# x plus attention stored into out, and the recurrence's output added to it by an accumulating DMA

**Profile.** How to read it: one execution, slowest core, us unless ns; L and a number is a source line. 1 busy time by engine, 2 the same in 40 slices (tenths; PEclk the granted TensorE clock), 3 DMA queues, 4 the chain that set the end, 5 groups by cost and what they waited for, 6 DMA issues and landing times. The chain is left out here.

```text
span 5920.7 us, 245837 instructions
## 1 busy us (share of the span) xinstructions
PE 5770.8 (97%) x97543; PEld 4951.8 (84%) x97543; DVE 4346.4 (73%) x9391; ACT 3443.0 (58%) x6194; POOL 4165.2 (70%) x3630
## 2 busy tenths in 40 slices
PE   7999999999999999999999999999999999899987
PEld 6888888888888888888888888888888888788776
DVE  6888888888888888888888888888888888333333
ACT  4555555655565556555555655555655555455554
POOL 6888888888888888888888888888888888200000
PEclk9999999999999999999999999999999999999999
DMA  2333333333333333333333333333333333699998
GB/s 79 107 101 108 99 107 99 107 102 104 105 101 107 99 107 100 108 100 106 100 107 99 107 100 106 104 102 107 100 107 100 108 99 102 245 414 415 403 369 325
DMA packets 435639, 838.50 MB, mean 142 GB/s; under 512 B 23954, under 2 KB 225666, under 8 KB 435586
## 3 DMA queue, kind: packets, MB, share of 16 engines
q1 hardware_dynamic: 435586, 837.77, 42.2%
HBM read 420.21 MB, written 308.28 MB: 123 GB/s over the span
## 5 line engine op out<-in xcount | busy, mean ns | idle before, releaser
L294 POOL TENSOR_TENSOR lg<-lg,mx 113x784 f32<-113x784 f32 x1024 | 1736.1, 1695 | 862.7 <-DVE mx L604 862.7
L585 DVE TENSOR_TENSOR lg<-s_bank,bias 113x784 f32<-113x784 f32 x1024 | 997.1, 974 | 909.5 <-PE s_bank L379 909.5
L470 ACT ACTIVATE pT<-p_bank 98x784 f32<-98x784 f32 x1024 | 844.2, 824 | 848.9 <-PE p_bank L363 848.9
L395 PE MATMUL p_bank<-va,pT 98*64 98x34 f32 (+1 forms) x32768 | 1146.8, 221 | 3.4 <-ACT pT L470 3.4
L395 PEld LDWEIGHTS p_bank<-va,pT 98*64 98x64 f32 (+1 forms) x32768 | 1031.4, 130 | 141.5 <-ACT pT L470 4.7
L482 ACT ACTIVATE oT<-p_bank 128x196 f32<-128x196 f32 x1024 | 523.5, 511 | 1052.4 <-PE p_bank L408 1052.4
L604 DVE TENSOR_REDUCE mx<-lg 113x16 f32<-113x784 f32 x1024 | 981.1, 958 | 0.1
L363 PE MATMUL p_bank<-identity,lg 113*98 113x113 f32 x8192 | 964.7, 260 | 12.6 <-DVE on L597 11.1
L363 PEld LDWEIGHTS p_bank<-identity,lg 113*98 113x98 f32 x8192 | 822.0, 128 | 36.4 <-issue 12.1
L264 POOL TENSOR_TENSOR rs<-st,minus_half 112x14 f32<-112x14 f32 x260 | 674.1, 2593 | 20.4
L379 PEld LDWEIGHTS s_bank<-kB,qT 32*49 32x49 f32 x32768 | 384.7, 118 | 357.7 <-issue 284.8
(11 more groups left out here) (105 smaller groups left out, 8977.3 us busy)
## 6 DMA issues: line engine op xcount, KB each, us to landing
xr<-x_rec SPq DMA_DIRECT2D x102, 2048.0 KB, 15.8
x_rec<-rec SPq DMA_DIRECT2D x256, 784.0 KB, 4.6
va<-vv SPq DMA_DIRECT2D x1024, 104.1 KB
xs<-in_x SPq DMA_DIRECT2D x256, 392.0 KB, 5.0
rec<-in_x SPq DMA_DIRECT2D x256, 392.0 KB, 3.9
out<-yo SPq DMA_DIRECT2D x98, 1024.0 KB, 11.3
bias_runs<-in_rel_bias SPq DMA_DIRECT2D x14, 18.6 KB
wq_in<-in_w_q SPq DMA_DIRECT2D x1, 64.0 KB
```

The source lines that it names most:

```text
L294: nc.gpsimd.tensor_tensor(lv, lv, mx[d % 2][:, :, None].to_broadcast([QR, NH * GP, N]), ALU.subtract).then_inc(shifted, 1)
L395: mm = nc.tensor.matmul(p_bank[64 * i:64 * i + rows, 0, (g * HP + j) * 2 * VC:(g * HP + j + 1) * 2 * VC], pT[d % 2][:, col:col + rows], va ...
L470: nc.scalar.activation(pT[d % 2][:, :].rearrange("p (w n) -> p w n", n=N), p_bank[0:N2, :, :].rearrange("p g (w n) -> p (g w) n", n=64)[:, ...
L585: nc.vector.tensor_tensor(lg[d][:, :, :, :], s_bank[0:QR, :, 0:GP * N2].rearrange("p j (g e) -> p j g e", g=GP), bias[:, :, None, :].to_br ...
```

**Starting point.**

- median of 3 runs: 5923.6 us
- the profiled execution: 5922.46 us, span 5920.7 us
- mean granted TensorE clock: 0.997
- busy over the span: PE 97%, PE weight load 84%, VectorE 73%, ScalarE 58%, GpSimd 70%
- DMA: 838.50 MB moved, one hardware queue, 42.2% of 16 engines' span
- HBM: 420.21 MB read, 308.28 MB written
- L925, the addition into `yo`: 392 times, 262.3 us busy, 689 ns each; VectorE idle before it 526.0 us, 383.0 us of that ended by the DMA out<-yo

**Computes.**

```python
x = x + window_attention(layernorm(x))      # 7x7 windows, 8 heads, @ w_o + b_o
t = x.reshape(16, 12544, 128)
Wx = layernorm(t) @ W.T                     # then batch norm over all tokens, gamma, beta
def step(yt, wx_t):                         # a scan over the 12544 tokens of an image
    yt = sigmoid(wx_t + yt @ V.T)
    return yt, yt
out = t + scan(step, 0, Wx)
```

**Change tried.** Phase A keeps x2 and u in buffers and DRAM arrays of their own, and stores x2 a second time, into out. Phase B loads u alone. VectorE copies the turned y into `yo`, and GpSimd issues the store with `accum_op=ALU.add`, which adds `yo` to what out holds. Loads into `xr` now wait for TensorE alone. For a repeated pass, out is first restored from the stored x2.

```diff
@@ -204,8 +210,8 @@
                 if exists(s - 1):
 
                     if exists(s - 3):
-                        sp.wait_ge(rec_out[1 - par], 16 * nth(half, par, -3))
-                    sp.dma_start(rec[1 - par][:, :, 0:C], at_strip(x, s - 1)).then_inc(x_kept[1 - par], 16)
+                        sp.wait_ge(rec_out[1 - par], 48 * nth(half, par, -3))
+                    sp.dma_start(x2[1 - par][:, :, :], at_strip(x, s - 1)).then_inc(x_kept[1 - par], 16)
                 if exists(s + 1):
 
                     sp.wait_ge(evac["v"], 2 * (s + 2))
@@ -216,11 +222,13 @@
                 if exists(s - 2):
 
                     sp.wait_ge(evac["u"], 2 * (s - 1))
-                    sp.dma_start(at_strip(x1_rec, s - 2), rec[par][:, :, :]).then_inc(rec_out[par], 16)
+                    sp.dma_start(at_strip(x2_all, s - 2), x2[par][:, :, :]).then_inc(rec_out[par], 16)
+                    sp.dma_start(at_strip(u_all, s - 2), u[par][:, :, :]).then_inc(rec_out[par], 16)
+                    sp.dma_start(at_strip(out_strips, s - 2), x2[par][:, :, :]).then_inc(rec_out[par], 16)
 
             bodies(sp, body)
             for i in range(2):
-                sp.wait_ge(rec_out[i], 16 * (NS // 2))
+                sp.wait_ge(rec_out[i], 48 * (NS // 2))
 
         @block.gpsimd
         def _(pool):
@@ -616,14 +624,17 @@
 NMADE = 9
 
 
-def phase_b(nc, NS, SEGS, x1_rec, ffn_vT, gamma, beta, out, identity, minus_half, acc1, acc2):
+def phase_b(nc, NS, SEGS, x2_all, u_all, ffn_vT, gamma, beta, out, identity, minus_half, acc1, acc2):
     COLS = 128 * NG
     HALVES = 2
     HC = COLS // HALVES
     CHUNKS = HALF // CS
     WCH = WARM // CS
     TOKENS = float(NS * ST)
-    recs = x1_rec.rearrange("s p t c -> (s p t) c").rearrange("(g p u) c -> p g u c", g=NG, u=HALF)
+    us = u_all.rearrange("s p t c -> (s p t) c").rearrange("(g p u) c -> p g u c", g=NG, u=HALF)
+    again_rows = 4 * ST // PW
+    x2_rows = x2_all.rearrange("s (r p) t c -> (s r) (p t c)", r=again_rows)
+    out_rows = out.rearrange("(s r p t) c -> (s r) (p t c)", s=NS, r=again_rows, t=WS)
     outs = out.rearrange("(g p u) c -> p g u c", g=NG, u=HALF)
     with ExitStack() as ctx:
         def sb(name, shape, dt=F32):
@@ -654,7 +665,7 @@
         c_col = sb("c_col", [C, 1])
         v_a = sb("v_a", [C, C])
         v_aT = sb("v_aT", [C, C])
-        xr = [sb(f"xr{i}", [128, NG, CS, REC]) for i in range(4)]
+        xr = [sb(f"xr{i}", [128, NG, CS, C]) for i in range(4)]
         y = sb("y", [C, 2 * CS, COLS])
         yo = [sb(f"yo{i}", [128, NG, CS, C]) for i in range(2)]
         ends = sb("ends", [C, COLS])
@@ -762,24 +775,16 @@
                         b = (k4 + d) % 4
 
                         starts = isinstance(q, int) and q + d < 4
-                        if ps.warm or (isinstance(ps.p, int) and starts):
-                            at_least(sp, z_psum, HALVES * CS * (ps.base + (0 if starts else q + d - 3)))
-                        else:
-                            sp.wait_ge(yo_ready, CS * (ps.tail_base + (0 if starts else q + d - 3)))
+                        at_least(sp, z_psum, HALVES * CS * (ps.base + (0 if starts else q + d - 3)))
                         sp.dma_start(xr[b][:, :, :, :],
-                                     recs[:, :, bass.ds(CS * (ps.offset + q + d), CS), :]).then_inc(x_in[b], 16)
-                if has(ps, q - 1) and not ps.warm:
-                    par = (k4 - 1) % 2
-                    sp.wait_ge(yo_ready, CS * (ps.tail_base + q))
-                    sp.dma_start(outs[:, :, bass.ds(CS * (q - 1), CS), :], yo[par][:, :, :, :]).then_inc(out_done[par], 16)
+                                     us[:, :, bass.ds(CS * (ps.offset + q + d), CS), :]).then_inc(x_in[b], 16)
 
             def one_pass(ps):
+                if not (ps.warm or isinstance(ps.p, int)):
+
+                    sp.wait_ge(pass_written, 2 * ps.p)
+                    sp.dma_start(out_rows, x2_rows).then_inc(restored, 16)
                 bodies(sp, ps, body)
-                if not ps.warm:
-                    for par in range(2):
-
-                        sp.wait_ge(out_done[par], 16 * (ps.p + 1) * (CHUNKS // 2))
-                        sp.sem_inc(pass_written, 1)
 
             passes(sp, one_pass)
 
@@ -799,7 +804,7 @@
             def turn_in(k4, k, h):
 
                 for i in range(2):
-                    nc.tensor.matmul(z_bank[h][k % 2][:, 128 * i:128 * i + 128], xr[k4][:, 2 * h + i, k, C:REC],
+                    nc.tensor.matmul(z_bank[h][k % 2][:, 128 * i:128 * i + 128], xr[k4][:, 2 * h + i, k, :],
                                      identity[:, :], is_transpose=True, start=(i == 0), stop=False, skip_group_check=True)
 
             def body(ps, q, k4):
@@ -868,6 +873,26 @@
             nc.gpsimd.tensor_scalar(w_ve[:, :], var[:, :], BN_EPS, None, ALU.add).then_inc(w_ve_ready, 1)
             pool.wait_ge(w_ve_ready, 1)
             nc.gpsimd.tensor_tensor(w_rs[:, :], w_ve[:, :], minus_half[:, 0, 0:1], ALU.pow).then_inc(prep, 1)
+
+            def body(ps, q, k4):
+                if has(ps, q - 1) and not ps.warm:
+                    par = (k4 - 1) % 2
+                    pool.wait_ge(yo_ready, CS * (ps.tail_base + q))
+                    pool.sem_inc(adding, 1)
+                    nc.gpsimd.dma_start(outs[:, :, bass.ds(CS * (q - 1), CS), :], yo[par][:, :, :, :],
+                                        accum_op=ALU.add).then_inc(out_done[par], 16)
+
+            def one_pass(ps):
+                if not (ps.warm or isinstance(ps.p, int)):
+                    pool.wait_ge(restored, 16 * ps.p)
+                bodies(pool, ps, body)
+                if not ps.warm:
+                    for par in range(2):
+
+                        pool.wait_ge(out_done[par], 16 * (ps.p + 1) * (CHUNKS // 2))
+                        pool.sem_inc(pass_written, 1)
+
+            passes(pool, one_pass)
 
         @block.vector
         def _(dve):
@@ -922,9 +947,8 @@
                     if k == 1 and not (isinstance(q, int) and q < 2 and isinstance(ps.p, int) and ps.p == 0):
                         stores = ps.stores(chunk % 2, before if isinstance(before, int) else after(q, 0)) - 1
                         dve.wait_ge(out_done[chunk % 2], 16 * stores)
-                    nc.vector.tensor_tensor(yo[chunk % 2][:, :, (k - 1) % CS, :],
-                                            yT_bank[use][:, :].rearrange("p (g c) -> p g c", c=C),
-                                            xr[chunk][:, :, (k - 1) % CS, 0:C], ALU.add).then_inc(yo_ready, 1)
+                    nc.vector.tensor_copy(yo[chunk % 2][:, :, (k - 1) % CS, :],
+                                          yT_bank[use][:, :].rearrange("p (g c) -> p g c", c=C)).then_inc(yo_ready, 1)
 
             def one_pass(ps):
                 bodies(dve, ps, body)
```

The other places that read or write the record (the statistics, the second layer norm, the sums for the batch norm) take x2 or u in its stead, for example:

```diff
-                    nc.vector.tensor_tensor(rec[par][:, lo:hi, 0:C], src, rec[par][:, lo:hi, 0:C],
+                    nc.vector.tensor_tensor(x2[par][:, lo:hi, :], src, x2[par][:, lo:hi, :],
                                             ALU.add).then_inc(evac["o"], 1)
```

More of the change, by code:

```diff
@@ L69, in sb @@
             return ctx.enter_context(nc.sbuf_tensor(name, shape, dt))
+        x2_all, u_all = [x1_rec.rearrange("s p t c -> (s p t c)")[i * NS * ST * C:(i + 1) * NS * ST * C]
+                         .rearrange("(s p t c) -> s p t c", p=PW, t=WS, c=C) for i in range(2)]
         identity = sb("identity", [128, 128])
@@ L74, in build, with phase_a @@
         acc2 = sb("acc2", [PW, WS, C])
-        phase_a(nc, NS, x, w_q, w_k, w_v, w_o, b_o, rel_bias, ffn_wT, ident, x1_rec, identity, minus_half, acc1, acc2)
-        phase_b(nc, NS, 2 * NS // images, x1_rec, ffn_vT, gamma, beta, out, identity, minus_half, acc1, acc2)
-def phase_a(nc, NS, x, w_q, w_k, w_v, w_o, b_o, rel_bias, ffn_wT, ident, x1_rec, identity, minus_half, acc1, acc2):
+        phase_a(nc, NS, x, w_q, w_k, w_v, w_o, b_o, rel_bias, ffn_wT, ident, x2_all, u_all, out, identity, minus_half, acc1, acc2)
+        phase_b(nc, NS, 2 * NS // images, x2_all, u_all, ffn_vT, gamma, beta, out, identity, minus_half, acc1, acc2)
+def phase_a(nc, NS, x, w_q, w_k, w_v, w_o, b_o, rel_bias, ffn_wT, ident, x2_all, u_all, out, identity, minus_half, acc1, acc2):
     with ExitStack() as ctx:
@@ L99, in phase_a @@
         xs = [sb(f"xs{i}", [PW, WS, C]) for i in range(2)]
-        rec = [sb(f"rec{i}", [PW, WS, REC]) for i in range(2)]
+        x2 = [sb(f"x2_{i}", [PW, WS, C]) for i in range(2)]
+        u = [sb(f"u_{i}", [PW, WS, C]) for i in range(2)]
         bn = [sb(f"bn{i}", [PW, 2, WS, 6]) for i in range(2)]
@@ L153, in phase_a @@
         acc2_done = sem("acc2_done")
+        out_strips = out.rearrange("(s p t) c -> s p t c", p=PW, t=WS)
         def exists(strip):
@@ L272, in body @@
                         at_least(pool, acc1_done, s - 3)
-                        nc.gpsimd.tensor_tensor(acc1[:, :, :], acc1[:, :, :], rec[1 - par][:, :, C:REC],
```

(13 more changed lines are left out.)

**Outcome.** The edit cost 4.4% of the run time.

The changed kernel takes 6184.78 us (median of 4 runs, 6172.6 to 6196.12) against 5924.11 us for the kernel before (4 runs on the same chip): ratio 1.0441, 95% interval 1.0417 to 1.0465. The prediction was 5960 us with a range up to 6150, so the side was right, for a reason that it did not give, and the size far off. The profiled execution took 6172.6 us with a span of 6170.9 us.

What follows compares the result with a forecast made beforehand. The prediction took the tensor engine to bound the attention part and DMA the recurrence. To 5923.6 us it added 2 (extra store), 34 (recurrence) and 3 (last accumulate), rounded to 5960 us, range 5842 to 6150.

Steps and rivals of the forecast that it cites:

- the side: Whole kernel: slower by over 0.2%, chance 0.58, against 0.33 for faster by over 0.2% and 0.09 for within 0.2%.
- one more store of 392 KB a strip hides behind the attention: Attention part, 256 strips: the extra store hides behind a tensor engine 99% busy; 0 to 5 us allowed.
- 34 us to be lost in the recurrence: Recurrence, 98 chunks: an accumulate 5% to 10% above twice a plain store loses 0.35 us a chunk.
- The accumulate's price: Recurrence's store: twice a plain store, plus something for the addition and for descriptors made in software by GpSimd.
- TensorE's floor: Recurrence: 1.74 us a step between waits, 6.96 us a chunk, 682 us in all, set by the tensor engine.
- the 87 us that less traffic could have given back: Recurrence: the most to be won from less traffic, from about 770 us down to the tensor engine's 682 us.
- The condition that the store must not land much later: Recurrence, two yo buffers: landing much later than 11.3 us would make the vector engine wait longer than 383 us.
- kept the HBM traffic the same: Recurrence: the accumulate also reads out, so a chunk still has 2 MB read and 1 MB written.
- The chunk in phase B: Recurrence, four steps: about 8.2 us after the change for 7.85 us before, with DMA as the bound.
- The end: End of the kernel: the last accumulate adds some 3 us.
- The prediction's other side: Recurrence: accumulate costs no more than a plain store, 5.1 us a chunk, 5842 us in all; faster had chance 0.33.
- Its sum, 2 + 34 + 3: Whole kernel: 2 us for attention's extra store, 34 us for the recurrence, 3 us for the last accumulate.

**Why the prediction failed.**

**Main cause, which the prediction set at nothing.** It said that one more store of 392 KB a strip hides behind the attention, as the DMA engines are a third busy and TensorE is 99% busy, and allowed 0 to 5 us. Phase A became 262 us longer, 1.02 us for each of 256 strips, and that is the whole loss of the kernel (span 250 us longer). The share of busy time was the wrong thing to read. The reload of x into the buffer waits until all stores of that buffer have landed, and it was on the edge before: in the strip looked at it was issued 5.07 us after the store and, with a median of 3.9 us on its way, landed about 0.1 us before VectorE added b_o. With three stores it waited for the third, 5.0 us on its way, and went out 6.22 us after the first. VectorE then waited 0.36 us a strip, and, which cost more, started its addition behind a GpSimd subtraction instead of ahead of it, so that the addition took 1.96 us for 1.12. TensorE, 99% busy, had no time to spare: from 200 to 5000 us its wait for VectorE's scaling of a later block grew from 7.6 to 211.3 us, 0.9 us a strip.

**The side came out by luck.** "Slower" rested on 34 us to be lost in the recurrence, which in fact became 16 us shorter; all that was lost, and more, came from the term allowed 0 to 5 us. With the loss of phase A taken away and the accumulate kept, the kernel was 23 us faster than before, where the prediction expected it some 37 us slower.

The runs bear out the main cause. With all transfers and buffers of the changed kernel kept, but the two stores of x plus attention issued as soon as it is there, some 3 us earlier, the addition was back at 1.08 us, TensorE's wait for that scaling at 1.1 us in all, and the kernel at 5900.25 us, 23 us below the kernel before (ratio 0.9967, interval 0.9956 to 0.9977). With the extra store alone put into the kernel before, it took 6238.97 us: VectorE waited 1.25 us a strip for the reload. With no DMA touched, but the addition moved 0.86 us of work later on VectorE, it took 1.83 us in place of 1.12, and the kernel 6030.82 us. So neither the 20% of extra bytes nor the split of the record into two buffers is the cause; the time at which the reload lands is, and behind it the order in which VectorE and GpSimd start.

The Trainium skill, "SBUF — State Buffer", section "Who interferes with whom", says that a VectorE instruction with two SBUF inputs contends with a GpSimd instruction that reads SBUF, that the shared port pair is an exclusive lock, and that the order of issue decides which of the two blocks. The trace agrees: in one strip of the kernel before, the addition (both inputs in SBUF) started 0.16 us ahead and the subtraction took 2.28 us in place of 1.50; after, the subtraction was ahead by 0.27 us, and the addition took 2.18 us and ended 0.95 us after it.

**The accumulate's price: the size was right, its reason is not shown.** The prediction estimated twice a plain store and something more. Measured: 5.8 us of all 16 engines for 1024 KB, against 2.8 us for the plain store of the same bytes, 2.1 times. With the plain store in its place, which leaves x plus attention out of the result, the recurrence ran from first to last write of its output in 679.7 us, the 682 us that the prediction had named as TensorE's floor, against 760.3 us with the accumulate: the 81 us between them, nearly all of the 87 us that less traffic could have given back, go to the accumulate, be it by its time on the engines or by its landing (10.9 us against 4.6) with only two output buffers, which no run tells apart. The condition that the store must not land much later held: 10.9 us for 11.3, and VectorE waited 370 us for it and not 383. The Trainium skill, "Collectives: The Full Stack", section "The bandwidth ceiling: the fold count and why AG ≠ RS ≠ AR", puts the halved rate of a ring's ReduceScatter, whose DMA adds, down to its two source reads. The ratio of 2.1 agrees, though no run here separates the second read from the addition. The prediction had counted this read and so kept the HBM traffic the same; the profile's count fell from 420.21 to 313.26 MB read and is the same 313.26 MB with the plain store, so it shows no read of out by the accumulate. The accumulate also went in more packets than the plain store, 528 for 272 per 1024 KB; a load of 1024 KB in 518 packets took only 2.7 us, which speaks against their number as the cause, but it is no store.

**The chunk in phase B: the side missed.** The prediction put it at 8.2 us for 7.85, 34 us lost. It was 760.3 / 391 x 4 = 7.78 us for 7.94, 16 us won. Two terms were off. An accumulate and a load, 5.8 + 2.7 = 8.5 us of engine time a chunk, would take 8.2 us at the share of 1.03 that the kernel before reached; but the share rose to 1.10 with two queues at work. And the kernel before slowed from 415 to 367 GB/s in the second half, while the changed kernel held 268 to 270 GB/s from 5500 to 6100 us. At its first rate the kernel before took 7.6 us a chunk, less than the 7.78 of the changed one, so by these rates the 16 us were won against the slow half alone. Why before slowed was not tried and stays open.

**The end: near.** Some 3 us more were allowed for the last accumulate to land; from the last write of yo to the end it was 13.5 us for 8.9, 5 us more.

The prediction's other side, 5842 us, needed an accumulate at the price of a store; both that and phase A spoke against it. Its sum, 2 + 34 + 3, should have read 262 - 16 + 5, by the spans.

**What to carry to other kernels.**

That the DMA engines are a third busy does not make one more DMA free; something may wait for its landing: look up which buffer it holds, what reload waits for that buffer, and how long before its reader that reload lands now. The margin of 0.1 us here was none. Issue each store as soon as its own data is there, not together with the last of the group, and look at which of VectorE and GpSimd starts first when both read SBUF: with no DMA added, a start 0.6 us behind GpSimd's made VectorE's addition 0.7 us longer. An accumulating DMA takes a load off the engines, but it cost 2.1 plain stores here, so it gave next to nothing (16 us of 776) in a stretch with the DMA engines full.

**What the runs showed of the hardware.**

- A 112x896 float32 addition of VectorE out of SBUF takes 1.08 us, and 1.83 to 2.18 us when a GpSimd operation on SBUF has started before it; in one strip each of two kernels it then ended 0.95 us after the GpSimd operation's end. Held up by the DMA for longer, it took 1.56 us in one strip of a third kernel and ended 0.94 us after. A GpSimd operation of 0.22 us that came up behind it took 1.08 us.
- GpSimd's issue of a 1024 KB DMA took 1.28 us of its time with the accumulation and 0.75 us without; landing took 10.9 us for 4.6.
- A store of 392 KB landed in 5.7 us out of a buffer with 512-byte runs and in 5.0 us out of one with 3584-byte runs, in somewhat different company.
- The profile counted 313.26 MB of HBM reads both with the accumulating and with the plain store of the same 98 chunks.
